# Routing numbers that travel inside the slot rows, in a vision transformer with a mixture of experts on one core

## The chip, the cores and the metric

The kernel runs on one core of a Trainium2 chip, as one launch. The metric is the device time of the whole launch in microseconds (us). The three timed runs of the kernel before lie between 3236.18 and 3242.58 us, with a median of 3239.3 us. The profile is a further execution of the same program.

A core has five engines with queues of their own: PE (TensorE, matrix products), DVE (VectorE), ACT (ScalarE), POOL (GpSimd) and SP (SyncE, which here only starts transfers). They wait for each other through semaphores. Sixteen DMA engines move data between DRAM and the on-chip memory.

## The reference

Sixty-four images of 224 x 224 become 197 tokens of 128 values each (196 patches and a class token). Two transformer blocks, one attention block of another kind and a mixture of eight experts follow, with a layer norm after each of the last two. Cut to what matters here:

```python
h = _L0_tok_ref(x, ...)                    # patches, 2 transformer blocks, rmsnorm
h = _layernorm(h + _L0_attn_ref(h, ...))   # attention on -(q-k)^2
h = _layernorm(h + _L0_ffn_ref(h, ...))    # the experts

def _L0_ffn_ref(x, ln_g, ln_b, w_r, b_r, W1, b1, W2, b2):
    h = (x - mu) * jax.lax.rsqrt(var + LN_EPS) * ln_g + ln_b
    logits = jnp.einsum('btd,ed->bte', h, w_r) + b_r
    topk_vals, topk_idx = jax.lax.top_k(logits, 2)
    gates = jax.nn.softmax(topk_vals, axis=-1)
    hid = jax.nn.gelu(jnp.einsum('nd,edf->nef', hf, W1) + b1, approximate=False)
    expert_stack = jnp.einsum('nef,efd->ned', hid, W2) + b2
    gathered = jnp.take_along_axis(expert_stack, idx_flat[:, :, None], axis=1)
    return x + jnp.sum(gathered * gates_flat[:, :, None], axis=1).reshape(B, T, d)
```

Each of the 12,608 tokens needs two of the eight experts, so there are 25,216 pairs of a token and an expert. Each expert has a hidden layer of 512.

## The kernel before

The work runs in three stages.

**Stage 1** takes each image through everything up to the routing. Tokens are handled as two halves of 99 (`HT`). Every step of an image has a name (`patch0`, `q0`, `values1`, `place`, `send3` and so on). The function `plan` holds a list of all steps with an engine, a duration, a due time and the steps that must come first. It plays the five queues forward, always takes the ready step that is due first, and so writes down the order of each engine. That order is fixed in the program. The four-score groups (`duo`) are its heartbeat: 768 of them, one in four of an attention window. When an image is done, DVE works out for each half and each choice the row ("slot") that the token gets in its expert's region of the DRAM table `slot_x` (`count`, `place`, `number`). POOL then scatters with indirect DMAs (`send`, lines 712 to 726): for each half and each choice one scatter of the token's 128 values into `slot_x`, and one of the pair's number into a second table, `slot_pair`, with one integer per slot. That makes `SENDS` = 8 scatters per image. The tables are prepared beforehand: `slot_pair` is filled with numbers of unused rows, and `slot_x` is cleared piece by piece (`clear_rows`), since regions are only partly filled.

**Stage 2** works through 58 blocks of 512 slots, each of one expert. `work` holds for every block its expert and its first row, so SP must load these from the on-chip memory into registers (`value_load`) before it can start a transfer. For block n, PE transposes the rows (`turn_tokens`), multiplies by the first weight in three passes of split numbers (`hidden`) and by the second weight (`results`). PE's order is turn n+1, hidden n, results n-1. DVE splits the tokens (`low_tokens` n+1) and the first weight (`split_w1` n+1), then adds the bias to the results (`copy_results` n-1). POOL scatters each result to its pair's row in `pair_rows`, four indirect DMAs per block, with the pair numbers in `eidx` as addresses. All of stage 2 has two buffers of each kind. SP's loop for block n (lines 644 to 665) waits in this order and starts in this order: the rows of block n+2 (once n is transposed), the first weight of block n+1, called w1 below (once the activation of n-1 is done), the second weight of n, w2 (once the results of n-2 are copied), and the pair numbers of n (`load_numbers`, once the scatters of n-2 have landed, `y_stored`, since they read the same `eidx`).

**Stage 3** reads each token's two results from `pair_rows`, weighs and adds them, applies the layer norm and writes the output.

The rows below name instructions by line: L1605 and L1607 are `split_w1`, L1598 and L1600 `low_tokens`, L1614 `copy_results`, L1226 `turn_tokens`, L1218 `hidden`, L1247 `results`, L751 the scatters of results, L725 the scatters of stage 1, L615/L616 the load of rows, L620/L621 the load of pair numbers, L629 the load of an expert's number and L742 the end of stage 1 on POOL.

## Time and profile before

| | |
|---|---|
| median of 3 timed runs | 3239.3 us |
| profiled execution, its own time | 3231.96 us |
| its span, first to last instruction | 3230.1 us |
| granted TensorE clock, mean over the span | 0.946 of 2.4 GHz |
| stage 1 | 0 to about 2590 us |
| stage 2 | about 2600 to 3124 us |
| stage 3 | 3124 to 3230 us |
| busy over the span | PE 88%, DVE 71%, ACT 53%, POOL 33% |

The profiled execution's own time is 1.9 us above its span, and 7.3 us below the median. Busy shares are averages over three stages with different limits, so each stage has to be read by itself. Durations are in us unless marked ns. A row of the chain of waits is a piece of work on the path that ended last, with its start and its length.

### The profile page before, as it was taken

The numbers are of one execution on the slowest core, as the hardware profiler recorded it, in microseconds if no ns is written. First come the engines' busy times: TensorE is split into PE (matmuls) and PEld (weight loads), VectorE is DVE, ScalarE is ACT, GpSimd is POOL, SyncE is SP. The second block draws the span as 40 slices with busy tenths as digits, with TensorE's granted clock in tenths as the row PEclk, the third lists the DMA queues.
The fourth block names the chain that finished last, engine by engine and source line by source line (L and its number), as shares of the span: only waits on it lengthen the run. The fifth ranks groups of instructions, "written<-read, shape, count | busy, mean of one in ns | idle before, by whom it ended". The sixth has DMA issues, their size and how long they took to land. (4 is left out here: it accounts for less than half of the span.)

```text
span 3230.1 us, 81449 instructions
## 1 busy us (share of the span) xinstructions
PE 2838.1 (88%) x30566; PEld 2388.2 (74%) x30566; DVE 2307.2 (71%) x7195; ACT 1702.9 (53%) x3425; POOL 1059.2 (33%) x1134
## 2 busy tenths in 40 slices
PE   6899999999999999999999999999998568888840
PEld 5688778878877887887887788788787457777740
DVE  4688878878888878887888888788787433333348
ACT  2455555555555555555555555565565234334334
POOL 0033333333333333333333333333333334444430
PEclk8899999999999999999999999999999589999985
DMA  5021222112112212211111211222100134444448
GB/s 168 3 46 45 45 49 58 44 44 46 45 44 45 46 44 47 60 44 45 45 45 44 46 45 45 46 52 54 45 9 9 27 112 125 129 125 132 125 149 238
DMA packets 165977, 211.22 MB, mean 65 GB/s; under 512 B 33168, under 2 KB 115344, under 8 KB 165520
## 3 DMA queue, kind: packets, MB, share of 16 engines
q1 hardware_dynamic: 136176, 171.82, 20.7%
q0 software_dynamic: 25856, 28.32, 3.0%
q10 hardware_dynamic: 3616, 6.46, 0.7%
q8 instruction: 235, 3.85, 0.6%
q14 instruction: 94, 0.77, 0.1%
HBM read 111.93 MB, written 94.53 MB: 64 GB/s over the span
## 5 line engine op out<-in xcount | busy, mean ns | idle before, releaser
L1366 DVE TENSOR_REDUCE nm<-scores 99x4 f32<-99x788 f32 x768 | 749.2, 976 | 103.4 <-PE scores L1015 100.6
L812 ACT ACTIVATE ptw<-scoresT 99x792 f32<-99x792 f32 x768 | 634.2, 826 | 241.5 <-PE scoresT L1027 227.1
L710 POOL TENSOR_TENSOR rn<-ms,minus_half 99x2 f32<-99x2 f32 (+1 forms) x384 | 310.6, 811 | 1278.8 <-DVE ms L1314 829.9
L725 POOL DMA_INDIRECT slot_pair<-toku,slotu x256 | 253.5, 990 | 413.5 <-DVE toku L1500 341.0
L1027 PE MATMUL scoresT<-q_lo,k_lo 32*99 32x198 f32 x3072 | 341.4, 266 | 8.5 <-DVE nm L1366 3.1
L1120 PE MATMUL misc<-hT,wp 128*115 128x198 f32 x1536 | 342.2, 362 | 3.9 <-DVE hT L1331 3.9
L1015 PE MATMUL scores<-k_lo,q_lo 32*99 32x198 f32 (+1 forms) x3072 | 341.1, 267 | 0.0
L751 POOL DMA_INDIRECT pair_rows<-ptw,eidx x232 | 241.8, 1042 | 292.4 <-DVE ptw L1614 235.7
L1082 PE MATMUL misc<-ptw,va 99*32 99x198 f32 (+1 forms) x6144 | 307.2, 340 | 29.5 <-DVE q_hi L1386 17.2
L1027 PE MATMUL scoresT<-q_hi,k_hi 32*99 32x198 f32 x2048 | 270.3, 293 | 60.7 <-DVE nm L1366 45.7
L990 PE MATMUL misc<-hT,wp 128*128 128x198 f32 x1536 | 320.5, 341 | 1.2 <-DVE hT L1334 0.7
L770 ACT ACTIVATE sq<-xT 128x198 f32<-128x198 f32 x384 | 141.2, 368 | 290.2 <-DVE xT L1409 220.9
L1120 PEld LDWEIGHTS misc<-hT,wp 128*115 128x115 f32 x1536 | 272.4, 195 | 18.7 <-DVE hT L1331 7.7
L1027 PEld LDWEIGHTS scoresT<-q_lo,k_lo 32*99 32x99 f32 x3072 | 239.3, 163 | 56.9 <-issue 23.9
L725 POOL DMA_INDIRECT slot_x<-hmr,slotu x256 | 252.0, 984 | 78.0 <-issue 78.0
L1027 PEld LDWEIGHTS scoresT<-q_hi,k_hi 32*99 32x99 f32 x2048 | 172.0, 161 | 142.7 <-DVE nm L1366 83.5
L1082 PEld LDWEIGHTS misc<-ptw,va 99*32 99x32 f32 (+1 forms) x6144 | 196.1, 111 | 101.9 <-issue 59.5
L1015 PE MATMUL scores<-k_hi,q_hi 16*99 16x198 f32 x2048 | 271.2, 294 | 0.0
L990 PEld LDWEIGHTS misc<-hT,wp 128*128 128x128 f32 x1536 | 253.7, 192 | 18.6 <-issue 6.9
L1605 DVE CAST ew_hi<-wp 128x512 fp32r<-128x512 f32 x58 | 24.8, 427 | 306.5 <-DMA wp<-in_experts 306.5
L827 ACT ACTIVATE thw<-misc 115x198 f32<-115x198 f32 x384 | 129.4, 337 | 209.2 <-PE misc L1120 208.4
L1015 PEld LDWEIGHTS scores<-k_lo,q_lo 32*99 32x99 f32 (+1 forms) x3072 | 235.9, 163 | 0.0
(167 smaller groups left out, 6281.1 us busy)
## 6 DMA issues: line engine op xcount, KB each, us to landing
slot_x<-zeros SPq DMA_DIRECT2D x64, 788.0 KB, 9.4
imgs<-in_img SPq DMA_DIRECT2D x64, 594.0 KB, 5.5
wp<-in_experts SPq DMA_DIRECT2D x58, 320.0 KB, 3.9
imgs<-slot_x SPq DMA_DIRECT2D x60, 256.0 KB, 2.7
wp<-in_experts SPq DMA_DIRECT2D x59, 258.0 KB, 2.9
ptw<-pair_rows SPq DMA_DIRECT2D x24, 512.0 KB, 4.9
stream_rows<-srows SPq DMA_DIRECT2D x64, 99.0 KB
thw<-stream_rows ACTq DMA_DIRECT2D x24, 256.0 KB, 3.9
```

The source lines that it names most:

```text
L710: pool.tensor_tensor(rn[s][:, 0:width], ms[s][:, 0:width], minus_half[:, 0:width], ALU.pow).then_inc(rn_ready[s], 1)
L725: pool.indirect_dma_start(out=dst, out_offset=bass.IndirectOffsetOnAxis(ap=slotu[s][0:rows, n:n + 1], axis=0), in_=src, in_offset=None).th ...
L751: pool.indirect_dma_start(out=pair_rows, out_offset=bass.IndirectOffsetOnAxis(ap=eidx[k][:, c:c + 1], axis=0), in_=ey[k][:, c, :], in_offs ...
L770: act.activation(sq[s][:, :], xT[s][:, :], ACT.Square).then_inc(sq_ready[s], 1)
L812: act.activation(pt[m % 2][:, 2 * p:2 * p + 2, :, :], both_heads(scoresT_all), ACT.Exp, scale=SCALE).then_inc(exp_done, 1)
L827: act.activation(th[s][:, int(step[5]), :], ps[0:FP, 0:TP], ACT.Tanh, scale=0.5).then_inc(th_ready[s], 1)
L990: mm = pe.matmul(ps[:, g * TP:(g + 1) * TP], w(f"{name}_{a}")[:, g * D:(g + 1) * D], hT[s][:, :], start=True, stop=True)
L1015: mm = pe.matmul(scores[e][0:HT, k * TP:(k + 1) * TP], q[s][r:r + rows, g, k * HT:(k + 1) * HT], key[s][r:r + rows, g, :], start=(part == ...
L1027: mm = pe.matmul(scoresT[e][0:HT, k * TP:(k + 1) * TP], key[s][r:r + HK, g, k * HT:(k + 1) * HT], q[s][r:r + HK, g, :], start=(part == 0), ...
L1082: mm = pe.matmul(ps[32 * j:32 * j + 32, g * TP:(g + 1) * TP], va[s][0:rows, k, 4 * g + j, :], pt[m % 2][0:rows, 4 * g + j, k, :], start=(k ...
L1120: mm = pe.matmul(ps[0:FP, k * TP:(k + 1) * TP], w(f"{name}_{l}")[:, f * FP:(f + 1) * FP], hT[s][:, :], start=True, stop=True)
L1366: dve.tensor_reduce(nm[m % WIDE][:, :, p // 2, j:j + 2, HD].rearrange("p k e -> p e k"), both_heads(scores_all)[:, :, :, 0:T], AX.X, ALU.m ...
```

## The change

A slot's row grows from 128 to 136 values (`ROW`). The eight new ones hold, for each expert, where the result goes if this expert computes it: the address of the token's first choice in the column of the first expert, and that of the second choice in all others. So the same 136 values can be sent to both slots of a token, `slot_pair` is gone, and there are 4 scatters per image. In stage 2 the addresses come with the rows. DVE loads the block's expert number into a register, picks that column (`take_numbers`) and keeps it in `kept`; an empty slot has zero there, and the maximum with `spill` turns it into an unused row. `copy_results` turns `kept` into the integers `eidx` just before it makes the results. SP no longer loads pair numbers and no longer waits for `y_stored` in its loop. It waits for `idx_taken` before it starts the rows, because the new rows overwrite the column that DVE reads. Clears are 200 rows of 136 values for each expert, from 100 partitions. `plan` subtracts a number from the table `EARLIER` from a step's due time, by the kind of step.

```diff
-SENDS = 8
+SENDS = 4
...
+ROW = D + EXPERTS
+CLEAR_PARTS = 100
+SPILL = 2 * BLK
...
+EARLIER = {
+    "add1": -1950, "biased": -450, "divide0": 4300, "divide1": -2600, "divide2": 850, "down0": -4450, "gate0": -4650,
+    "gate1": 5500, "glu0": 700, "k1": 300, "k_copy0": -750, "k_copy2": -850, "logits": 800, "max": 3500, "mean0": -50,
+    "mean4": -4450, "patch1": -400, "place": -1800, "q0": 200, "q1": -1900, "q2": -2050, "recip1": 2550, "root0": 3950,
+    "rows": 1050, "scaled0": -1250, "slots": 450, "sum3": 900, "sum4": 850, "turn1": 850, "v2": -5500,
+}
...
+def kind_of(key):
+
+    if key[0] in ("duo", "max", "exp", "split", "turned", "lift"):
+        return key[0]
+    return key[1][:-1] if key[1][:3] in ("glu", "tan", "gat") else key[1]
...
     def step(key, engine, busy, due, after, takes=(), ends=()):
+        due -= EARLIER.get(kind_of(key), 0)
         steps[key] = (engine, busy, due, [x for x in after if x is not None], takes, ends)
...
-    slot_x = nc.dram_tensor("slot_x", [all_slots, D], F32, kind="Internal").ap()
-    slot_pair = nc.dram_tensor("slot_pair", [all_slots, 1], U32, kind="Internal").ap()
-    pair_rows = nc.dram_tensor("pair_rows", [2 * pairs + all_slots, D], F32, kind="Internal").ap()
+    slot_x = nc.dram_tensor("slot_x", [all_slots, ROW], F32, kind="Internal").ap()
+    pair_rows = nc.dram_tensor("pair_rows", [SPILL + 2 * pairs, D], F32, kind="Internal").ap()
...
-        hmr = each("hmr", [HT, 2, D])
+        hmr = each("hmr", [HT, 2, ROW])
...
-        no_pair = ptw[1][:, 0:all_slots // 128].bitcast(U32)
+        empty = sb("empty", [CLEAR_PARTS, 2, ROW])
...
+                first = n * 2 * CLEAR_PARTS
+                sp.dma_start(regions[:, first * ROW:(first + 2 * CLEAR_PARTS) * ROW].rearrange("e (p n) -> p e n", p=CLEAR_PARTS),
+                             empty[:, :, :].rearrange("p r d -> p (r d)")[:, None, :].to_broadcast([CLEAR_PARTS, EXPERTS, 2 * ROW])
+                             ).then_inc(rows_cleared[n % CLEARS], 16)
...
@@ -614,12 +630,6 @@
 
                 row = sp.value_load(work[0:1, 1, block], min_val=0, max_val=all_slots - BLK)
                 sp.dma_start(exr[k], slot_x[bass.ds(row, BLK), :].rearrange("(p c) d -> p c d", p=128)).then_inc(x_loaded[k], 16)
-
-            def load_numbers(block, k):
-
-                row = sp.value_load(work[0:1, 1, block], min_val=0, max_val=all_slots - BLK)
-                sp.dma_start(eidx[k][:, :], slot_pair[bass.ds(row, BLK), :].rearrange("(p c) o -> p (c o)", p=128)
-                             ).then_inc(idx_loaded[k], 16)
...
             for k in range(2):
-                load_numbers(slice(k, k + 1), k)
-            for k in range(2):
                 sp.wait_ge(turned, k + 1)
+                sp.wait_ge(idx_taken[k], 1)
                 load_rows(slice(k + 2, k + 3), k)
             sp.wait_ge(act_done, EC)
             load(0, expert_of(slice(2, 3)), 0, E1, w1_loaded[0])
...
                     turns = sp.snap(it * 2 + (k + 3))
                     chunks = sp.snap(it * (2 * EC) + (k + 2) * EC)
                     done = sp.snap(it * 2 + (k + 3))
-                    sent = sp.snap(it * (16 * BC) + 16 * BC)
+                    taken = sp.snap(it + 2)
 
                     wait_apart(sp, turned, turns)
+                    wait_apart(sp, idx_taken[k], taken)
                     load_rows(bass.ds(it * 2 + (k + 4), 1), k)
 
                     wait_apart(sp, act_done, chunks)
@@ -659,14 +669,12 @@
 
                     wait_apart(sp, y_ready, done)
                     load(k, e, E1, E2, w2_loaded[k])
-                    wait_apart(sp, y_stored[k], sent)
-                    load_numbers(bass.ds(it * 2 + (k + 2), 1), k)
...
                 if piece == 0:
-                    if i == 0:
-                        pool.wait_ge(table_cleared, 16)
                     pool.wait_ge(slot_step[s], (i // SLOTS + 1) * SLOT_STEPS)
                     pool.wait_ge(rows_cleared[i % CLEARS], 16 * (i // CLEARS + 1))
                     drained(pool, (i, "rows"))
-                n = piece // 2
-                k = n // 2
+                k = piece // 2
                 rows = T - HT if k else HT
-                src, dst = (hmr[s][0:rows, k, :], slot_x) if piece % 2 else (toku[s][0:rows, n:n + 1], slot_pair)
                 pool.indirect_dma_start(
-                    out=dst, out_offset=bass.IndirectOffsetOnAxis(ap=slotu[s][0:rows, n:n + 1], axis=0), in_=src, in_offset=None
+                    out=slot_x, out_offset=bass.IndirectOffsetOnAxis(ap=slotu[s][0:rows, piece:piece + 1], axis=0),
+                    in_=hmr[s][0:rows, k, :], in_offset=None
                 ).then_inc(slots_sent[s], 16)
...
-                    wait_apart(pool, idx_loaded[k], it * 16 + 16)
+                    wait_apart(pool, idx_ready[k], it + 1)
...
                 dve.tensor_copy(slotu[s][:, :], slotf[s][:, :])
-                dve.tensor_copy(toku[s][:, :], tokf[s][:, :]).then_inc(slot_step[s], 1)
+                dve.scalar_tensor_tensor(
+                    out=hmr[s][:, :, D:ROW], in0=oneh[s][:, :, :].rearrange("p (k c) e -> p k c e", c=2)[:, :, 0, :],
+                    scalar=-float(pairs), in1=tokf[s][:, :, None].to_broadcast([HT, 2, EXPERTS]), op0=ALU.mult, op1=ALU.add
+                ).then_inc(slot_step[s], 1)
...
                 if pair is not None or k >= 2:
                     dve.wait_ge(y_stored[k % 2], same(pair, k, 16 * BC, -16 * BC))
+                dve.wait_ge(idx_taken[k % 2], same(pair, k, 1))
+                dve.tensor_copy(eidx[k % 2][:, :], kept[k % 2][:, :]).then_inc(idx_ready[k % 2], 1)
                 dve.tensor_tensor(ey[k % 2], y_bank[k % 2][:, :].rearrange("p (c n) -> p c n", c=BC),
                                   eb2[k % 2][:, None, :].to_broadcast([128, BC, D]), ALU.add).then_inc(y_ready, 1)
 
+            def take_numbers(pair, k):
+
+                block = slice(k, k + 1) if pair is None else bass.ds(pair * 2 + k, 1)
+                e = dve.value_load(work[0:1, 0, block], min_val=0, max_val=EXPERTS - 1)
+                dve.wait_ge(x_loaded[k % 2], same(pair, k, 16))
+                if pair is not None or k >= 2:
+                    dve.wait_ge(idx_ready[k % 2], same(pair, k, 1, -1))
+                dve.tensor_tensor(kept[k % 2][:, :], exr[k % 2][:, :, bass.ds(e + D, 1)].rearrange("p c o -> p (c o)"),
+                                  w("spill")[:, k % 2 * BC:(k % 2 + 1) * BC], ALU.max).then_inc(idx_taken[k % 2], 1)
+
...
             with dve.Fori(0, blocks // 2 - 2) as it:
                 for k in (3, 4):
                     low_tokens(it, k + 1)
                     split_w1(it, k + 1)
                     copy_results(it, k - 1)
+                    take_numbers(it, k + 1)
...
-    put("token", np.concatenate([t + (c * 2 * images + k * images + s) * HT for s in range(SLOTS) for k in range(2) for c in range(2)], 1))
+    put("token", np.concatenate([t + SPILL + (2 * images + k * images + s) * HT for s in range(SLOTS) for k in range(2)], 1))
     put("inv", np.full((128, 1), 1.0 / D, np.float32))
+    put("spill", np.arange(128, dtype=np.float32)[:, None] * (2 * BC) + np.arange(2 * BC, dtype=np.float32)[None, :])
```

**SP in stage 2.** One block's part of SP's loop, from the load of rows to the last transfer. `imgs` holds the rows, `wp` the weights (516 columns are w1, 640 are w2). Before (the wait for `turned` stands a few rows earlier):

```order
L616 ISA
L616 DMA imgs<-slot_x 128x512
L536 REGISTER_ALU
L625 ISA [waits act_done]
L625 DMA wp<-in_experts 128x516
L625 ISA [waits y_ready]
L625 DMA wp<-in_experts 128x640
L620 ISA [waits y_stored1]
L620 TENSOR_LOAD work
L620 ISA x2
L621 REGISTER_ALU
L621 DMA eidx<-slot_pair 128x4
```

And now:

```order
L631 ISA [waits turned,idx_taken1]
L631 TENSOR_LOAD work
L631 ISA x2
L632 ISA
L632 DMA imgs<-slot_x 128x544
L552 REGISTER_ALU
L635 ISA [waits act_done]
L635 DMA wp<-in_experts 128x516
L635 ISA [waits y_ready]
L635 DMA wp<-in_experts 128x640
```

The last five rows, with the wait for the scatters, are gone. A wait for `idx_taken` now stands ahead of the rows, and w1 and w2 are queued behind it.

**DVE in stage 2.** One block's part of DVE's loop. `ex` are tokens, `ew` the first weight, `ptw<-misc` the results. Before:

```order
L1598 TENSOR_SCALAR ex_full<-scores,wp 128x512 [waits tokens_high]
L1600 TENSOR_TENSOR ex_lo<-ex_full,ex_hi 128x512 [waits tokens_full]
L1605 CAST ew_hi<-wp 128x512 [waits w1_loaded1]
L1607 TENSOR_TENSOR ew_lo<-wp,ew_hi 128x512 [waits w1_high]
L1610 REGISTER_ALU
L1614 TENSOR_TENSOR ptw<-misc,wp 128x512 [waits y_stored1,y_full]
```

And now:

```order
L1604 TENSOR_SCALAR ex_full<-scores,wp 128x512 [waits tokens_high]
L1606 TENSOR_TENSOR ex_lo<-ex_full,ex_hi 128x512 [waits tokens_full]
L1611 CAST ew_hi<-wp 128x512 [waits w1_loaded1]
L1613 TENSOR_TENSOR ew_lo<-wp,ew_hi 128x512 [waits w1_high]
L1621 CAST eidx<-kept 128x4 [waits idx_taken1,y_stored1,y_full]
L1622 TENSOR_TENSOR ptw<-misc,wp 128x512
L1628 ISA
L1628 TENSOR_LOAD work
L1628 ISA x2
L1632 ISA [waits idx_ready1,x_loaded1]
L1632 TENSOR_TENSOR kept<-imgs,wp 128x4
```

Between the split of the weight and the results stands the conversion of the addresses. Behind the results stand a register load and the pick of the column.

**POOL at the end of stage 1.** The last sends; `hmr2` and `toku2` belong to image 62, `hmr3` and `toku3` to image 63, and `rn3<-ms3` is the inverse root that image 63's routing waits for. Before:

```order
L725 DMA slot_pair<-toku2,slotu2 103424x1
L725 DMA slot_pair<-toku3,slotu3 103424x1
L725 DMA slot_x<-hmr2,slotu2 103424x128
L725 DMA slot_x<-hmr3,slotu3 103424x128
L725 DMA slot_pair<-toku3,slotu3 103424x1
L725 DMA slot_x<-hmr3,slotu3 103424x128
L725 DMA slot_pair<-toku3,slotu3 103424x1
L725 DMA slot_x<-hmr3,slotu3 103424x128
L725 DMA slot_pair<-toku3,slotu3 103424x1
L725 DMA slot_x<-hmr3,slotu3 103424x128
```

And now:

```order
L717 TENSOR_TENSOR rn2<-ms2,minus_half 99x4
L728 DMA slot_x<-hmr2,slotu2 103424x136 x3
L717 TENSOR_TENSOR rn3<-ms3,minus_half 99x4
L728 DMA slot_x<-hmr2,slotu2 103424x136
L728 DMA slot_x<-hmr3,slotu3 103424x136 x4
```

Image 63 has four scatters behind its own routing instead of eight, and of image 62 only one is left behind the inverse root.

**PE in the middle of stage 1.** The place where image 26 is finished. `scores` and `scoresT` are the four-score groups, `misc<-wp,xT1` the token rows and logits of image 26, `misc<-hT0` a projection of image 30, `misc<-wp,rn` the spreading of an inverse root. Before:

```order
L1027 MATMUL scoresT<-q_lo4,k_lo4 99x198 x2
L1015 MATMUL scores<-k_lo3,q_lo3 99x198 x2
L969 MATMUL misc2<-wp,sq2 99x96 x2
L969 MATMUL misc2<-wp,ysq2 99x96 x2
L1148 MATMUL misc0<-wp,xT1 99x128 x2
L1157 MATMUL misc1<-wp,xT1 99x8 x2
L969 MATMUL misc3<-wp,sq1 99x96 x2
L1027 MATMUL scoresT<-q_hi4,k_hi4 99x198 x2
L1015 MATMUL scores<-k_hi3,q_hi3 99x198 x2
L1027 MATMUL scoresT<-q_lo4,k_lo4 99x198 x2
```

And now:

```order
L1114 MATMUL misc1<-aT2,wp 128x198
L993 MATMUL misc0<-hT0,wp 128x198 x2
L983 MATMUL misc2<-wp,rn2 128x99 x4
L1030 MATMUL scoresT<-q_hi4,k_hi4 99x198 x2
L1018 MATMUL scores<-k_hi3,q_hi3 99x198 x2
L1030 MATMUL scoresT<-q_lo4,k_lo4 99x198 x2
L1018 MATMUL scores<-k_lo3,q_lo3 99x198 x2
L1030 MATMUL scoresT<-q_hi4,k_hi4 99x198 x2
L1018 MATMUL scores<-k_hi3,q_hi3 99x198 x2
L1030 MATMUL scoresT<-q_lo4,k_lo4 99x198 x2
```

The projection of image 30 (`hT0`) now stands ahead of a score group in which image 26's last steps are still to come. Before, that projection came after image 26's token rows and logits. The instructions are the same; their neighbours are others. PE's order is unchanged in the first 40 planned steps and all but unchanged in the last 40 (two swaps of neighbours).

## Rows read from the trace of the kernel before

**Rows 1.** The page, first line.
```profile
span 3230.1 us, 81449 instructions
```

**Rows 2.** Windows of the middle of stages 1, 2 and 3; busy us, counts.
```profile
core 0: us, PE busy (x) PEld busy (x) DVE busy (x) ACT busy (x) POOL busy (x), PEclk, DMA share, GB/s
200.00:2400.00 2200.00, 2102.51 (x24755) 1765.34 (x24748) 1797.82 (x5701) 1287.44 (x2680) 726.51 (x799) 0.99 0.20 46
2640.00:3080.00 440.00, 369.81 (x2414) 325.70 (x2413) 157.66 (x250) 176.51 (x251) 209.92 (x200) 0.97 0.41 127
3124.00:3230.00 106.00, 0.00 (x0) 0.00 (x0) 85.39 (x446) 49.26 (x125) 0.00 (x0) 0.50 0.80 237
```

**Rows 3.** Waits of PE, 200 to 2200 us: us, times, longest.
```profile
PE scoresT L1027 <- DVE nm L1366: 35.3, 53, 0.8
...
PE misc L980 <- POOL rn L710: 4.6, 20, 0.2
```

**Rows 4.** Waits of SP, 2640 to 3080 us.
```profile
SPq L537 <- DMA pair_rows<-ptw,eidx: 180.5, 50, 4.2
```

**Rows 5.** Waits of DVE, 2640 to 3080 us.
```profile
DVE ew_hi L1605 <- DMA wp<-in_experts: 276.0, 50, 6.7
```

**Rows 6.** Chain of waits, one turn of it in stage 2: start, us, what.
```profile
2808.81 2.78 DMA pair_rows<-ptw,eidx
...
2811.76 0.27 SPq L620
...
2812.47 0.33 SPq L621
...
2814.61 0.33 SPq L615
...
2815.39 0.34 SPq L616
...
2816.07 3.02 DMA wp<-in_experts
...
2819.12 0.44 DVE ew_hi L1605
...
2820.19 0.69 DVE ptw L1614
...
2821.76 1.16 POOL pair_rows L751
...
2825.98 3.60 DMA pair_rows<-ptw,eidx
```

**Rows 7.** The page, DMA issues: count, KB each, us to landing.
```profile
imgs<-slot_x SPq DMA_DIRECT2D x60, 256.0 KB, 2.7
```

**Rows 8.** All scatters of results: duration ns min/median/max, first and last start.
```profile
L751 POOL DMA_INDIRECT pair_rows<-ptw,eidx x232: 956/962/1476, 2621.1 to 3121.6; - x116
```

**Rows 9.** PE's instructions of one block, in order of time.
```profile
2818.19 0.65 PE L1226 MATMUL scores<-wp,imgs 128*128 128x128 f32 x4
2820.40 0.49 PE L1218 MATMUL scoresT<-ex_hi,ew_hi 128*128 128x512 f32 x1 [1.56 <-DVE ew_lo L1607]
...
2823.27 3.73 PE L1247 MATMUL misc<-wp,ptw 128*128 128x128 f32 x32
2826.84 0.60 PE L1226 MATMUL scores<-wp,imgs 128*128 128x128 f32 x4
```

**Rows 10.** DVE at the end of stage 1, in order of time.
```profile
2575.08 0.16 DVE L1500 CAST toku<-tokf 99x4 uint32<-99x4 f32 x1
...
2581.99 0.21 DVE L1583 TENSOR_TENSOR work<-of_row,wp 1x58 uint32<-1x58 f32 x1
```

**Rows 11.** Chain of waits at the end of stage 1.
```profile
2579.12 1.27 POOL slot_x L725
...
2587.30 0.96 POOL slot_x L725
2588.26 1.69 issue
...
2590.38 5.95 POOLq L742
```

51 lines of the change are left out of this document (23 added, 28 removed).

## The prediction

> **What bounds the kernel now.** I read the windows by stage first, then the waits of each stage, then the chain of waits. The profiled execution took 3231.96 us with a span of 3230.1 us [rows 1], 7.3 us below the median of 3239.3 us.
>
> In the middle of stage 1 PE is busy 2102.5 of 2200 us, 96%, and DVE 82% [rows 2]. So PE sets the pace, and all that could be regained there is PE's idle time, 97.5 us. The reader is to see that POOL is hardly in it: PE's waits for POOL's inverse roots are 4.6 us in 2000, against 35.3 us for DVE's maxima [rows 3].
>
> In stage 2 nothing is full: PE is busy 369.8 of 440 us, POOL 48%, DVE 36%, the DMA engines 41% [rows 2]. In these 440 us there are 50 blocks (50 waits of a kind, rows 4 and 5), which is 8.80 us each, and PE needs 369.8 / 50 = 7.40 us of it. What ends last is seen in the waits. SP waits for landed scatters in every block, 180.5 us in all [rows 4], and DVE waits in every block for w1, 276.0 us in all [rows 5]. The chain joins the two [rows 6]. A block's last scatter starts at 2808.81 and lands at 2811.59. Only then does SP load the pair numbers (2812.47), reach the rows (2815.39) and start w1 (2816.07). DVE's split begins at 2819.12, the results follow at 2820.19, POOL's scatters at 2821.76, and the last of those starts at 2825.98. That is 17.17 us for a loop that spans two blocks, since SP waits for the scatters of block n-2. Stage 2 is thus bound by SP standing behind the scatters, with w1 queued behind it.
>
> Stage 3 is DMA work (80% share, rows 2), reads the same bytes as before, and I leave it at its 106 us.
>
> **Stage 2: what goes.** The wait for the scatters leaves SP, and with it the load of pair numbers. The two-block loop is open. POOL is no bound: from results to its next group it needs 0.88 us, then 4.22 us to the start of its fourth scatter and 0.96 us for that one [rows 6, 8], 6.1 us a block. The landing of the scatters, 8.8 us behind the results, is still needed by the results two blocks later, over 14 us on.
>
> **Stage 2: what comes.** SP now waits for DVE's pick of the column ahead of the rows, and w1 and w2 stand behind that wait on SP. DVE does the pick of block n after the results of n-2, and those after the split of w1 of n-1. So there is a new loop of one block: pick, rows, w1, split, results, pick. Its terms:
> - DVE's semaphore to SP, SP's register load, start of the rows: 0.17 from landing to L620 plus 0.78 from L615 to L616 [rows 6], 0.95.
> - Rows to w1 on SP: 0.68. From w1's start to DVE's split: 3.05. From split to results: 1.07 [rows 6].
> - Conversion of the addresses, 128x4: the trace has 99x4 at 0.16 [rows 10], so 0.16. The results: 0.69 [rows 6].
> - DVE's register load. No DVE row shows one. Below is the bare load on SP, 0.27 to 0.33; above is 2.14 us, all that SP does from L621 to L615, two loads and a transfer's start among it. The nearest row is the 0.78 from L615 to L616, one load and its register work, and I take that [rows 6].
> - The pick, 128x4: 0.16 again.
>
> The sum is 0.95 + 0.68 + 3.05 + 1.07 + 0.16 + 0.69 + 0.78 + 0.16 = 7.54 us a block.
>
> PE's own loop is near it. In one block at full clock the transposes take 0.65 us and the products 6.44 us (2820.40 to 2826.84), 7.09 us without a wait [rows 9]; the mean of 7.40 us holds a granted clock of 0.97 of 2.4 GHz [rows 2]. The token split is hidden in the wait for w1 (276.0 / 50 = 5.5 us per block, rows 5). I take 7.54 us. The next thing late would be the rows: started some 2.5 us after the results and landing in 2.7 us [rows 7], they have about 2 us to spare before PE's next transpose but one.
>
> From the first to the last group of scatters there are 57 steps in 500.5 us less 4.2 for the last group's own scatters, 8.71 us each [rows 8, 6]. The gain is 57 x (8.71 - 7.54) = 67 us. The ends are 57 x (8.71 - 7.09) = 92 us, if PE alone is left, and with DVE's load at 2.14 us a loop of 8.90 us, 11 us lost.
>
> **A rule on the rows' length.** Rows of 544 B start off every round address, and they go ahead of w1 in one queue; today 256 KB land in 2.7 us [rows 7] and w1 in 3.02 [rows 6]. The Trainium skill ("DMA: Bandwidth & Descriptors", How a descriptor splits into AXI transactions) says that a descriptor not starting on a 256 B boundary is fetched from the boundary below, so that bytes are paid for and dropped. It speaks against this change, and no row here has such a start. As a mechanism of this kernel: 6% more bytes and about as much again dropped are 12% of 2.7 us, 0.3 us on w1's landing if the two share the engines fully. The loop is then 7.84 us and the gain 50 us. I hold it less likely, since the DMA engines are only 41% busy in this stage [rows 2] and a share of each landing time is no transfer.
>
> **End of stage 1.** POOL's sends follow each other every 1.27 us or so (0.96 plus 0.3) up to 2588.26, after which come 1.69 and 5.95 us of closing [rows 11]. Image 63's numbers are ready at 2575.24 [rows 10]. Four scatters of 1.27 us from there end near 2580.5, so 7.7 us go. DVE's block table is done at 2582.20 [rows 10], well before POOL would have closed (2580.5 + 8.1), so nothing takes its place.
>
> **Middle of stage 1.** Four sends per image leave POOL, worth at most the 5 us that PE waits there. DVE trades one small conversion for one small product, 0.16 for about as much. The clears and the longer rows lie beside PE's work on DMA engines that are 20% busy [rows 2]; if that cover went, POOL's sends would wait, not PE. The new order is the unknown part. It changes neighbours only, all durations stay, and it acts on 97.5 us of idle time. I take 5 us gained for order and POOL together, and as ends 30 us gained (a third of the idle time) and 25 lost. Beginning and first steps are unchanged: 0.
>
> **Sum.** 67 + 7.7 + 5 = 79.7 us off 3231.96 is 3152.3 us for an execution like the profiled one. With the 7.3 us between it and the median, that is 3159.6; I say 3159 us.
>
> **The rivals.**
> - *The pick loop is longer.* DVE's register load or w1 behind longer rows makes it 7.9 to 8.5 us. For it: two terms have no row of their own, and each block passes DVE, SP and DMA in series. Against it: every other term is copied from the chain. At 8.2 us the gain is 29 us, the time 3239.3 - 29 - 12.7 = 3197 us. The rule on alignment alone gives 3176 us.
> - *PE becomes the bound, or the new order also helps.* At 7.09 us per block and the same rest: 3239.3 - 92 - 12.7 = 3134.6 us; with 30 us in stage 1 instead of 5, 3134 us too. For it: less idle time in stage 2 may lift the clock from 0.97. Against it: the pick loop is 0.4 us longer than that.
> - *Slower: the new order starves PE in stage 1.* Place: 200 to 2400 us. PE's order is fixed, so each step that stands too early for its input holds the scores behind it, and DVE at 82% has little room to catch up. One point of PE's time there costs 22 us. It decides from 3.4 points, when PE's idle share passes from 4.4% to about 8% and eats the 75 us of the other terms; at 10% the time is 3239.3 - 74.7 + 123 = 3288 us. Against it: due times move by at most 5.5 us in the planner's figures, less than half of its window of 12.4 us, and PE's present waits are short (0.8 us at most for DVE's maxima, rows 3).
> - *Nothing much changes*: DVE's load near 2 us puts the pick loop at 8.7 us, or SP's turn is late for another reason; 3226 to 3239 us.
>
> **Numbers.** The forecast has 0.62, with 3143 to 3178 us as its own range (a pick loop of 7.3 to 7.75 us, stage 1 within 10 us either way of my term). PE-bound or a better order, below 3143: 0.14. The longer pick loop, 3178 to 3226: 0.15 (0.05 of it for the rule on alignment with something beside it). Nothing: 0.03. Slower: 0.06. The measurement can tell 0.2% of this kernel, about 6.5 us, so faster has 0.90, same 0.03 and slower 0.07. The range of 3125 to 3195 us leaves out about 0.05 below and 0.15 above.
>
> **What would show it.** In stage 2 of the changed kernel SP's waits for scatters must be gone, its longest wait is for DVE's pick, and the interval between blocks is 7.3 to 7.8 us with PE over 93% busy. DVE's wait for w1 falls from 5.5 us to about 3. If it is PE that waits for nothing, the second rival is right; if the time from pick to rows is over 1 us, or from results to pick over 1 us, the first. Stage 1 must end 8 us sooner by POOL, and PE's busy share in its middle stays at 95 to 97%. The forecast is wrong if the blocks stay above 8 us, or if stage 1's idle share leaves that band.

## The result, and the profile after

The changed kernel takes 3015.7 us (median of 4 runs, 3010.18 to 3020.97) against 3240.3 us for the kernel before on the same chip (4 runs, 3236.18 to 3242.58). The ratio is 0.931, with an interval of 0.9285 to 0.9331. I had forecast 3159 us and at least 3125. The profiled span fell from 3230.1 to 3008.3 us, by 221.8 us. Where it fell, read between four instructions that both traces have:

| stretch | before | after | change | forecast |
|---|---|---|---|---|
| start to POOL's closing row, stage 1 | 2590.4 | 2469.9 | -120.5 | -12.7 |
| closing row to first scatter of results | 30.7 | 29.2 | -1.5 | 0 |
| first to last scatter, stage 2 | 500.5 | 399.7 | -100.8 | -67 |
| last scatter to the end, stage 3 | 108.5 | 109.5 | +1.0 | 0 |

The head of the page after, which answers to [rows 1]:

```profile
span 3008.3 us, 81247 instructions
PE 2753.0 (92%) x30566; PEld 2372.8 (79%) x30566; DVE 2329.4 (77%) x7312; ACT 1710.1 (57%) x3425; POOL 788.2 (26%) x877
```

The windows of the changed kernel, which answer to [rows 2]. Columns are the stretch, its length, each engine's busy time and instructions, PE's granted clock, the DMA share and GB/s:

```profile
core 0: us, PE busy (x) PEld busy (x) DVE busy (x) ACT busy (x) POOL busy (x), PEclk, DMA share, GB/s
200.00:2200.00 2000.00, 1952.61 (x23529) 1680.27 (x23528) 1713.31 (x5417) 1231.72 (x2548) 475.35 (x542) 1.00 0.17 51
2510.00:2890.00 380.00, 376.17 (x2628) 343.29 (x2626) 186.59 (x378) 187.25 (x269) 211.62 (x218) 1.00 0.52 162
```

In the 2000 us of the middle of stage 1 PE idles for 47.4 us, and the granted clock is 1.00. In stage 2 PE idles for 3.8 of 380 us, where it idled for 70 of 440. The scatters of the results, all of stage 2 in one row (duration of the shortest, the median and the longest in ns, first and last start in us), answer to [rows 8]:

```profile
L755 POOL DMA_INDIRECT pair_rows<-ptw,eidx x232: 962/967/1444, 2499.1 to 2898.8; - x116
```

That is 399.7 us less 3.8 for the last group's own scatters, over 57 steps: 6.95 us a block instead of 8.71. SP's wait for scatters [rows 4] is gone. Two waits of the changed kernel between 2520 and 2880 us answer to [rows 4, 5] (who waits <- for whom: us in total, times, longest):

```profile
SPq L553 <- DVE kept L1632: 148.4, 51, 3.4
```

The first is SP's, the next is DVE's, in the same columns:

```profile
DVE ew_hi L1611 <- DMA wp<-in_experts: 155.9, 52, 3.6
```

SP now waits for DVE's pick. DVE waits 3.0 us a block for w1 instead of 5.5. The chain of waits of the changed kernel (start, duration, what) has two kinds of turn. The first block below is held by PE alone, the second goes through DVE's pick; they answer to [rows 6].

```profile
2609.23 1.37 PE misc L1221 x6
2610.60 3.57 PE misc L1250 x32
2614.17 0.44 PE scores L1229 x4
...
2656.70 1.64 PE scoresT L1221 x6
2658.34 1.37 PE misc L1221 x6
2659.71 3.58 PE misc L1250 x32
2663.63 0.34 DVE ptw L1622
2664.00 0.19 DVEq L1628
2664.48 0.17 DVE kept L1632
2664.82 0.27 SPq L631
2665.53 0.34 SPq L632
2666.22 3.52 DMA wp<-in_experts
2669.76 0.47 DVE ew_hi L1611
2670.26 0.70 DVE ew_lo L1613
2671.08 1.65 PE scoresT L1221 x6
```

From products to products (L1250 x32) a block of PE's alone takes 6.75 us (2603.85 to 2610.60). The path shown below it spans two blocks: PE's products at 2659.71, DVE's results and pick, the rows, w1, its split, and PE's next but one first product at 2671.08. Over all blocks the step is 6.75 us at the shortest, 7.65 at the longest and 6.95 in the mean. The granted clock of the stage rose from 0.97 [rows 2] to 1.00. POOL's end of stage 1 answers to [rows 11]:

```profile
2467.12 0.97 POOL slot_x L728
2468.09 1.35 issue
2469.87 4.66 POOLq L746
```

Image 63's numbers are ready at 2462.98 and the last send ends at 2468.09, 5.1 us later. It was 2575.24 to 2588.26, 13.0 us. So 7.9 us go here, forecast 7.7. What is left, 120.5 - 7.9 = 112.6 us, came out of stage 1 ahead of its end, for which I had said 5. Read by the step that turns an image's slot numbers into integers on DVE, 11.1 us of it lie ahead of the fifth image (314.5 us before, 303.4 after), 97.4 us in the 56 images behind it (to 2474.4 and 2365.9), and 3.8 us in the last three.

### The profile page after: what moved, and what is told of

The parts are those of the page before. It is cut to its first block and busy times, and to the rows that moved or that the text cites. A ratio compares the mean times of both kernels' runs of the same rounds, so it can differ in the third digit from the quotient of the medians.

```text
span 3008.3 us, 81247 instructions
## 1 busy us (share of the span) xinstructions
PE 2753.0 (92%) x30566; PEld 2372.8 (79%) x30566; DVE 2329.4 (77%) x7312; ACT 1710.1 (57%) x3425; POOL 788.2 (26%) x877
## 5 line engine op out<-in xcount | busy, mean ns | idle before, releaser
L1123 PE MATMUL misc<-hT,wp 128*115 128x198 f32 x1536 | 314.7, 343 | 1.1 <-DVE hT L1334 1.1
L993 PE MATMUL misc<-hT,wp 128*128 128x198 f32 x1536 | 302.5, 334 | 1.2 <-DVE hT L1337 0.7
L755 POOL DMA_INDIRECT pair_rows<-ptw,eidx x232 | 225.8, 973 | 206.0 <-DVE ptw L1622 148.5
L1123 PEld LDWEIGHTS misc<-hT,wp 128*115 128x115 f32 x1536 | 247.1, 181 | 27.8 <-issue 19.2
L993 PEld LDWEIGHTS misc<-hT,wp 128*128 128x128 f32 x1536 | 261.2, 192 | 2.8 <-DVE hT L1337 1.0
L1085 PEld LDWEIGHTS misc<-ptw,va 99*32 99x32 f32 (+1 forms) x6144 | 206.1, 111 | 58.8 <-issue 29.2
L1250 PEld LDWEIGHTS misc<-wp,ptw 128*128 128x128 f32 x1856 | 216.2, 192 | 5.0 <-DMA wp<-in_experts 0.3
L1250 PE MATMUL misc<-wp,ptw 128*128 128x128 f32 x1856 | 216.7, 275 | 0.1
```

Of the source, the lines that this page charges most:

```text
L755: pool.indirect_dma_start(out=pair_rows, out_offset=bass.IndirectOffsetOnAxis(ap=eidx[k][:, c:c + 1], axis=0), in_=ey[k][:, c, :], in_offs ...
L993: mm = pe.matmul(ps[:, g * TP:(g + 1) * TP], w(f"{name}_{a}")[:, g * D:(g + 1) * D], hT[s][:, :], start=True, stop=True)
L1085: mm = pe.matmul(ps[32 * j:32 * j + 32, g * TP:(g + 1) * TP], va[s][0:rows, k, 4 * g + j, :], pt[m % 2][0:rows, 4 * g + j, k, :], start=(k ...
L1123: mm = pe.matmul(ps[0:FP, k * TP:(k + 1) * TP], w(f"{name}_{l}")[:, f * FP:(f + 1) * FP], hT[s][:, :], start=True, stop=True)
L1250: mm = pe.matmul(ps, hid[k % 2][:, f, c * D:(c + 1) * D], ew2[k % 2][:, f, :], start=(f == 0), stop=(f == EC - 1))
```

## The experiments

All ratios are to the kernel before, with its interval.

**Is it the POOL or the order?** First I took the two parts of stage 1's change apart.

`s1_old_order`: the changed kernel, with the plan made as before. 3116.8 us (3115.42 to 3118.16), ratio 0.963 (0.9605 to 0.9662).

```diff
+PLAN_SENDS = 8
-EARLIER = { "add1": -1950, ... "v2": -5500 }
+EARLIER = {}
...
-                else:
-                    send(i, n_of(step))
+                elif n_of(step) % 2:
+                    send(i, n_of(step) // 2)
```

> The changed kernel with the order of every engine exactly as planned before (no table, eight sends in the plan); POOL skips every second send, so it issues 4 scatters per image in the old places. Theory 'order': stage 1's 112 us came from the new order, so this runs at about 3016 + 112 = 3128 us. Rival 'POOL': they came from the four scatters that left POOL's queue, since the inverse roots stand behind fewer of them, so this stays near 3016 us.

`s1_no_table`: only the table is emptied, `EARLIER = {}`. 3115.9 us (3102.17 to 3129.64), 0.963 (0.9527 to 0.9735).

> The changed kernel with an empty table EARLIER, so the order is planned from four sends per image alone. Theory 'order': the table is what matters, about 3110 to 3128 us. Rival 'plan': planning with four sends is already enough to fill POOL's and so PE's gaps, below 3040 us.

Both came out as the theory 'order' had it, at 3117 and 3116 us, though the two runs of `s1_no_table` lie 27 us apart. The window 200 to 2200 us of the kernel before (columns as above), which answers to [rows 2]:

```profile
200.00:2200.00 2000.00, 1911.58 (x22493) 1606.23 (x22487) 1633.65 (x5176) 1170.31 (x2438) 660.70 (x726) 0.99 0.20 47
```

The same window of `s1_old_order`:

```profile
200.00:2200.00 2000.00, 1910.77 (x22529) 1606.90 (x22528) 1637.87 (x5200) 1172.72 (x2443) 455.09 (x520) 0.99 0.17 49
```

The same window of `s1_no_table`:

```profile
200.00:2200.00 2000.00, 1926.72 (x22384) 1634.68 (x22383) 1634.87 (x5156) 1170.45 (x2425) 453.77 (x518) 0.97 0.17 48
```

POOL's busy time fell from 660.7 to 455.1 us and PE's idle time stayed at 89 us. So halving the scatters gives the middle of stage 1 next to nothing by itself (4.4 us over 56 images), and the table gives about 100 us on top. The row of `s1_no_table` shows something else: PE idles less than in `s1_old_order` (73 against 89 us), yet runs fewer matmuls (22384 against 22529), at a lower clock.

`s1_pool_full`: the new order, each send with a second scatter beside it, of one value per token to a place that nothing reads. 3262.9 us (3252.1 to 3263.86), 1.008 (1.005 to 1.0104).

```diff
                 pool.indirect_dma_start(
+                    out=slot_y, out_offset=bass.IndirectOffsetOnAxis(ap=slotu[s][0:rows, piece:piece + 1], axis=0),
+                    in_=hmr[s][0:rows, k, D:D + 1], in_offset=None
+                ).then_inc(slots_sent[s], 16)
+                pool.indirect_dma_start(
```

> The changed kernel, same order, but each send also scatters one value per token into a table that nobody reads, so POOL issues 8 scatters per image again. Theory 'order': only the end of stage 1 gets longer, by 4 x 1.27 to 8 us, 3021 to 3026 us. Rival 'POOL': stage 1 falls back, towards 3128 us.

A wait of its PE between 200 and 2200 us (total, times, longest):

```profile
PE misc L989 <- POOL rn L719: 89.5, 49, 1.9
```

Neither expectation held: it costs 247 us. Four sends now take twice the 1.2 us for which each is planned, and POOL's inverse root stands behind them, for which PE now waits 1.8 us in each image. PE's granted clock from 200 to 2200 us falls to 0.95.

`s1_table_8`: the kernel before, with nothing but the table added to its planner. 3187.3 us (3184.79 to 3189.75), 0.984 (0.981 to 0.9878).

```diff
+EARLIER = { "add1": -1950, ... "v2": -5500 }
...
+        due -= EARLIER.get(kind_of(key), 0)
```

> The kernel before (eight scatters, number table, old stage 2) with the table EARLIER added to its plan. Theory 'order alone': the table works without the other changes, 3240 - 100 = 3140 us. Rival 'only together': the table was made for a POOL with four sends and brings little or harm with eight, 3220 us or more.

Its window 200 to 2200 us:

```profile
200.00:2200.00 2000.00, 1915.51 (x22991) 1613.79 (x22989) 1649.75 (x5300) 1186.59 (x2490) 674.23 (x743) 1.00 0.21 47
```

It lies between the two expectations. Against the same window of the kernel before, PE's idle time is about the same (84.5 and 88.4 us), but the clock is 1.00 instead of 0.99, and 22991 matmuls run instead of 22493, 2.2% more. The clock accounts for 1.4% of that (1.000 against 0.986, the next table). With the short sends the table gives 100 us, without them 49 to 53. The plan counts eight sends here, so this is a third order, neither that of the kernel before nor that of the changed one.

**The clock.** I then cut 200 to 2200 us into 100 windows of 20 us, in each trace:

| kernel | mean clock | busy share | matmuls | windows under 0.95 |
|---|---|---|---|---|
| before | 0.986 | 0.956 | 22827 | 14 |
| after | 1.000 | 0.976 | 23880 | 0 |
| s1_old_order | 0.987 | 0.955 | 22853 | 14 |
| s1_no_table | 0.969 | 0.963 | 22731 | 21 |
| s1_table_8 | 1.000 | 0.958 | 23343 | 0 |
| s1_pool_full | 0.953 | 0.934 | 21720 | 37 |
| s1_only_max | 0.971 | 0.964 | 22759 | 18 |
| s1_no_max | 1.000 | 0.976 | 23770 | 0 |

(The counts add up windows, and a matmul on a border counts twice.) Matmuls divided by clock times busy share lies between 24,225 (before) and 24,460 (after), 1% apart. The pace of stage 1 follows the product of the two to that 1%, and the change raised both: 0.976 / 0.956 = 1.021 by less idle time and 1.000 / 0.986 = 1.014 by the clock. An image takes 36.83 us instead of 38.57, which is 1.047, so the product doesn't hold all of it. Counted over the same 56 images in each trace, in us an image (the last column is PE's busy time less what the clock cost of it):

| kernel | time | PE idle | lost to the clock | busy, at full clock |
|---|---|---|---|---|
| before | 38.57 | 1.75 | 0.50 | 36.32 |
| s1_old_order | 38.49 | 1.74 | 0.49 | 36.27 |
| s1_table_8 | 37.83 | 1.62 | 0.08 | 36.13 |
| s1_no_table | 38.68 | 1.45 | 1.22 | 36.00 |
| after | 36.83 | 0.90 | 0.00 | 35.93 |

Of the 97.4 us that the 56 images gained, 47 us are idle time, 28 us the clock, and 22 us a shorter busy time for the same matmuls. What shortened it isn't shown.

What a dip is: four windows of 3 us of the kernel before.

```profile
1388.00:1391.00 3.00, 3.00 (x31) 2.66 (x30) 2.90 (x13) 2.66 (x6) 0.00 (x0) 1.00 0.00 0
1391.00:1394.00 3.00, 1.40 (x23) 0.87 (x21) 2.97 (x9) 1.42 (x3) 1.55 (x2) 1.00 0.02 5
1394.00:1397.00 3.00, 3.00 (x20) 2.75 (x21) 2.13 (x9) 1.06 (x2) 2.17 (x3) 0.52 0.07 17
1397.00:1400.00 3.00, 3.00 (x41) 2.18 (x39) 2.08 (x6) 0.78 (x3) 2.31 (x3) 0.91 0.07 17
```

PE's rows in the second of them, from the timeline (start, duration, what, and in brackets how long PE stood idle ahead of it and for whom):

```profile
1392.14 0.33 PE L1027 MATMUL scoresT<-q_hi,k_hi 32*99 32x198 f32 x2 [0.76 <-DVE nm L1366]
...
1392.98 0.38 PE L980 MATMUL misc<-wp,rn 99*128 99x99 f32 x2 [0.23 <-POOL rn L710]
1393.97 0.39 PE L1027 MATMUL scoresT<-q_hi,k_hi 32*99 32x198 f32 x2 [0.61 <-DVE nm L1366]
```

Two waits for DVE's maxima and one for POOL stand in 3 us. Behind them PE is busy without a gap, at 0.52 of full clock, which is the level of 1.2 GHz. The two windows lose 3 x 0.48 + 3 x 0.09 = 1.7 us that appear nowhere as idle time. DVE is busy 2.97 of these 3 us: its maxima stand behind other steps of the image. The dips of the kernel before recur about every 117 us, three images, over which its order repeats. They stand at 14 of the 17 such places from 236 to 2090 us. At the other three (352, 1046 and 1277 us) PE waits 0.76, 0.23 and 0.60 us in the same way, and the granted clock stays at 1.00. So waits that stand together can bring the clock down and don't always.

The changed kernel has one wait of PE left in an image. Its row from 200 to 2200 us (total, times, longest):

```profile
PE misc L1003 <- DVE q_hi L1389: 39.8, 54, 0.7
```

And those of `s1_no_table`, which has a second wait in every image, 2.1 us ahead of it:

```profile
PE misc L998 <- DVE q_hi L1384: 37.5, 51, 0.7
PE scoresT L1025 <- ACT ot L815: 24.6, 51, 0.5
```

The first wait alone, 0.74 us, never had a dip behind it. Behind the pair, 0.48 and 0.73 us, the clock fell in 19 places from 200 to 2300 us.

**Which entries of the table?** The waits in the dip suggested the entry that plans the maxima 3.5 us sooner. `s1_only_max` keeps only `"max": 3500`: 3111.1 us (3088.12 to 3134.06), 0.961 (0.9438 to 0.9779). `s1_no_max` is the opposite, all entries but that one: 3022.4 us (3022.29 to 3022.40), 0.934 (0.9308 to 0.9362).

```diff
-EARLIER = { "add1": -1950, ... "max": 3500, ... "v2": -5500 }
+EARLIER = { "max": 3500 }
```

> The changed kernel with a table of one entry, max 3500: DVE's maxima over the scores are due 3.5 us earlier in the plan, all else as planned without a table. In the kernel before, PE's largest waits were for these maxima, which stood behind an image's routing steps on DVE, and a clock dip followed such waits. Theory 'maxima': this entry carries most of the table's 100 us, 3040 us or less. Rival 'the whole table': no single entry does it, 3090 us or more.

> The changed kernel with the table without its entry max. Theory 'maxima': most of the gain is lost, 3090 us or more. Rival 'the whole table': most is kept, 3050 us or less.

The theory fell: that entry alone leaves the dips, and without it there are none. The two runs of `s1_only_max` lie 46 us apart, but even the lower one is 72 us above the changed kernel.

`s1_pe_entries` keeps the 14 entries of PE's steps, `s1_other_entries` the 16 of DVE, ACT and POOL, and `s1_two_entries` the two of PE with the largest numbers. The three tables in that order:

```diff
+EARLIER = {"down0": -4450, "glu0": 700, "k1": 300, "logits": 800, "patch1": -400, "q0": 200, "q1": -1900, "q2": -2050,
+           "rows": 1050, "slots": 450, "sum3": 900, "sum4": 850, "turn1": 850, "v2": -5500}
...
+EARLIER = {"add1": -1950, "biased": -450, "divide0": 4300, "divide1": -2600, "divide2": 850, "gate0": -4650, "gate1": 5500,
+           "k_copy0": -750, "k_copy2": -850, "max": 3500, "mean0": -50, "mean4": -4450, "place": -1800, "recip1": 2550,
+           "root0": 3950, "scaled0": -1250}
...
+EARLIER = {"v2": -5500, "down0": -4450}
```

> The changed kernel with only the 14 entries of the table that shift steps of PE (down0, glu0, k1, logits, patch1, q0, q1, q2, rows, slots, sum3, sum4, turn1, v2). Theory 'PE's order': they carry the gain, since PE's queue is the full one; clock 1.00 in the middle of stage 1 and 3040 us or less. Rival 'only as a whole': clock dips remain (0.97 to 0.99) and 3070 us or more.

> The changed kernel with only the 16 entries of the table that shift steps of DVE, ACT and POOL. Theory 'PE's order': little of the gain, 3080 us or more with dips. Rival 'DVE's order': PE waits for DVE's products above all, so these entries carry it, 3040 us or less.

> The changed kernel with only the two largest of PE's entries in the table, v2 -5500 and down0 -4450 (both due later). Theory 'few steps': PE's part of the table works through these, 3060 us or less and no clock dips. Rival 'only together': they leave the dips and 3090 us or more.

They took 3044.4 us (3039.67 to 3049.04, ratio 0.940, 0.9376 to 0.9428), 3135.6 us (3134.72 to 3136.45, 0.968, 0.966 to 0.9707) and 3121.6 us (3118.43 to 3124.84, 0.965, 0.9601 to 0.969). The window 200 to 2200 us of `s1_pe_entries`:

```profile
200.00:2200.00 2000.00, 1948.31 (x23297) 1660.24 (x23288) 1686.73 (x5368) 1219.98 (x2520) 473.21 (x539) 1.00 0.17 50
```

And of `s1_other_entries`:

```profile
200.00:2200.00 2000.00, 1904.85 (x22332) 1612.89 (x22333) 1626.12 (x5143) 1166.53 (x2419) 451.74 (x516) 0.98 0.17 48
```

PE's entries give 72 of the 100 us at a clock of 1.00, at 3044.4 us where their theory asked for 3040. The others alone gain nothing (20 us above `s1_no_table`, whose own runs lie 27 us apart), and the two largest alone give nothing. The waits tell what PE's entries do: the pair shown above for `s1_no_table` is also in `s1_only_max` and `s1_two_entries` (24.7 and 25.1 us for ACT's `ot`), which have dips, and the wait for `ot` is gone in `s1_pe_entries`, `s1_no_max` and the changed kernel, which have none.

**Does a bunched wait bring the clock down?** `s1_pe_held` takes the changed kernel, which has no dips, and lets PE wait in every third image until an earlier image's rows have been stored, 16 holds in all. 3050.5 us (3050.03 to 3051.04), 0.943 (0.9388 to 0.9463).

```diff
+                if step == "proj0" and i in range(12, 60, 3):
+                    pe.wait_ge(rows_stored[(i - 3) % SLOTS], ((i - 3) // SLOTS + 1) * 16)
```

> The changed kernel in which PE, at the step proj0 of every third image from 12 to 57 (16 times), waits until the stream rows of the image three before have landed, about 1.7 us later than it would go on. Nothing else is changed. Theory 'a bunched wait lowers the clock': behind most of the 16 holds stands a stretch at half clock, as in the kernel before, and each hold costs its own 1.7 us and about as much again, 16 x 3.4 = 54 us, 3070 us. Rival 'only the wait costs': the granted clock stays 1.00 in the middle of stage 1 and the time rises by 16 x 1.7 = 27 us or less, 3043 us or less.

The added wait (total, times, longest) from 200 to 2200 us:

```profile
PE misc L1114 <- DMA stream_rows<-srows: 17.9, 16, 1.6
```

Windows of 6 us around two of the holds:

```profile
1046.00:1052.00 6.00, 4.77 (x36) 4.19 (x38) 3.60 (x19) 3.35 (x10) 0.00 (x0) 0.73 0.07 20
1157.00:1163.00 6.00, 4.21 (x47) 3.52 (x46) 4.83 (x24) 3.88 (x10) 1.01 (x1) 1.00 0.07 18
```

PE's rows with a wait in these two stretches (start, duration, what, idle time ahead of it and for whom):

```profile
1046.18 0.65 PE L1003 MATMUL misc<-wp,hT 128*99 128x128 f32 x4 [0.74 <-DVE q_hi L1391]
1048.59 0.93 PE L1114 MATMUL misc<-aT,wp 128*128 128x198 f32 x2 [1.05 <-DMA stream_rows<-srows]
...
1159.37 0.65 PE L1003 MATMUL misc<-wp,hT 128*99 128x128 f32 x4 [0.73 <-DVE q_hi L1391]
1161.80 0.60 PE L1114 MATMUL misc<-aT,wp 128*128 128x198 f32 x2 [1.06 <-DMA stream_rows<-srows]
```

The holds were 1.12 us each in the mean, shorter than I had expected. None of them stands alone: each comes 2.4 to 3.0 us behind the changed kernel's own wait for `q_hi`, so about 1.8 us of idle time stand together. The holds cost 17.9 us of waiting, and 34.8 us of time, between the two expectations. Behind 8 of the 16 the granted clock fell (the first window above), behind the other 8 it did not (the second). The clock's loss summed over 200 to 2300 us is 18.8 us, 6.8 of it behind the longest hold (1.64 us); 17.9 + 18.8 = 36.7 us lies between the cost by the times (34.8) and by the spans (39.9). So an added wait of about 1 us behind another of 0.74 can cost twice its length, and whether it does isn't told by its length. Without a hold, the wait of 0.74 us never brought the clock down.

**Stage 2.** `s2_wait_kept` puts SP's wait for the scatters of block n-2 back, and nothing else. 3077.5 us (3074.32 to 3080.73), 0.951 (0.9477 to 0.9548), 62 us more than the changed kernel.

```diff
+                    sent = sp.snap(it * (16 * BC) + 16 * BC)
...
+                    wait_apart(sp, y_stored[k], sent)
```

> The changed kernel with SP's wait for the landed scatters put back at the end of its loop, without any load of pair numbers. Theory 'the wait': the two-block loop closes again without the 1.04 us of loading numbers, about 16.1 us per two blocks or 8.1 per block instead of 6.95, 57 x 1.1 = 65 us more, 3081 us. Rival 'the load': what cost time was the load of numbers itself and its small packets, so this stays within 10 us of 3016.

Its scatters in stage 2 (min/median/max ns, first and last start):

```profile
L757 POOL DMA_INDIRECT pair_rows<-ptw,eidx x232: 962/967/1466, 2504.9 to 2961.1; - x116
```

SP's wait for them from 2540 to 2880 us:

```profile
SPq L553 <- DMA pair_rows<-ptw,eidx: 167.1, 43, 5.9
```

7.94 us a block, and the old wait is back as the one that ends last. The rest up to 8.71 I put down to the load of numbers, which stayed out; it was not put back by itself.

`s2_three_loads` adds two of DVE's register loads to each block. 3059.3 us (3054.03 to 3064.47), 0.945 (0.9421 to 0.9475).

```diff
+                dve.value_load(work[0:1, 0, block], min_val=0, max_val=EXPERTS - 1)
+                dve.value_load(work[0:1, 0, block], min_val=0, max_val=EXPERTS - 1)
```

> The changed kernel with two more register loads of the block's expert on DVE ahead of the one it uses, in every block. Theory 'hidden load': one load runs beside the results instruction (0.6 us from that instruction's start to the pick, where my forecast had 0.78 for the load behind 0.69 for the results), so of three loads at 0.5 to 0.7 us each two stand in the open; the pick loop goes from 7.0 to about 8.1 us and the time up by 57 x 1.1 = 63 us, 3079 us. Rival 'loads cost nothing' : within 10 us of 3016.

Its scatters:

```profile
L755 POOL DMA_INDIRECT pair_rows<-ptw,eidx x232: 965/971/1479, 2501.1 to 2941.9; - x116
```

7.67 us a block, 0.72 more than 6.95. A load isn't cheaper than expected, though: with the register work behind it, the added ones follow each other on DVE's queue by 0.63 us (2607.84 and 2608.47, the pick's wait at 2609.10), and from the start of the results to the pick it is now 1.58 us at the shortest, where it was 0.60. The block grew by less than these 0.98 us because the pick loop by itself had been shorter than a block (6.51 us, see the account below). With the two loads it is 7.49 us and binds.

`s2_w1_first` starts w1 ahead of the rows on SP. 3005.7 us (3004.78 to 3006.71), 0.928 (0.9256 to 0.9311). `w1_first_again` is the same kernel in five rounds: 3007.7 us (3001.27 to 3012.52), 0.929 (0.9272 to 0.9309).

```diff
+                    wait_apart(sp, act_done, chunks)
+                    load(1 - k, e_next, 0, E1, w1_loaded[1 - k])
+
...
-                    wait_apart(sp, act_done, chunks)
-                    load(1 - k, e_next, 0, E1, w1_loaded[1 - k])
```

> The changed kernel with SP's loop turned: w1 is started ahead of the rows, so it no longer stands behind the wait for DVE's pick. Theory 'pick loop': of the 6.95 us per block 0.2 us is the pick loop's, seen as single blocks of 7.0 us beside others of 6.76; they go, 57 x 0.19 = 11 us less, 3005 us. Rival 'PE alone': the blocks stay at 6.95 us, 3016 us.

> The same kernel as s2_w1_first, timed in five rounds for an interval. Expected 3005 us, about 11 us below the changed kernel's 3015.7, ratio to before 0.928.

The scatters of `s2_w1_first`:

```profile
L755 POOL DMA_INDIRECT pair_rows<-ptw,eidx x232: 962/967/1225, 2504.3 to 2893.0; - x116
```

Its window of stage 2:

```profile
2516.00:2880.00 364.00, 364.00 (x2587) 337.69 (x2586) 183.23 (x374) 184.64 (x269) 213.87 (x216) 1.00 0.56 168
```

First to last scatter is 388.7 us, 11.0 less than in the changed kernel, 6.75 us a block, and PE waits for nothing in 364 us. So 6.75 us is PE's floor, and the theory 'pick loop' priced this edit rightly: w1 stands no longer behind DVE's pick. This is the fastest kernel of the study. In whole times the gain of about 8 us is hardly told from the changed kernel's own scatter (the intervals overlap); the trace shows it.

## Why the prediction was wrong

**Middle of stage 1: the step that failed.** "It changes neighbours only, all durations stay, and it acts on 97.5 us of idle time. I take 5 us gained for order and POOL together, and as ends 30 us gained ... and 25 lost." It gained about 112 us. Four things were wrong in it.

- The stock was too small. [Rows 2] show a granted clock of 0.99 in that stretch, and I read it as full. It is 0.986, and the half-clock stretches are inside the busy time. Idle share and clock together left 5.7% to gain (1 - 0.986 x 0.956), not 4.4%.
- "All durations stay" is false. The same four matmuls (L993) take 1.53 us behind the hold of `s1_pe_held` where the clock fell and 0.83 us where it didn't, and the order is one of the things that decide whether there are dips: `s1_no_table` and the changed kernel differ in nothing else.
- The bound of a third of the idle time had no row behind it. The new order took 46% of it (88.4 to 47.4 us in 2000).
- Idle time was taken for all that an order can change. Over 56 images it gave 47 of 97.4 us, the clock 28, and 22 came out of PE's busy time at full clock, which is open. Another 11 us came ahead of the fifth image, where the prediction had nothing.

The runs showed a coupling too. I had added "order" and "POOL" as separate small terms. In the middle of stage 1 (56 images) fewer scatters alone give 4 us (`s1_old_order`), the table alone 41 us (`s1_table_8`), both together 97 us. The new order with eight scatters in its places costs 247 us in the whole time (`s1_pool_full`). The rival "the new order starves PE" describes that last kernel well; what kept it from the changed one is the shorter sends.

**Stage 2: what went was right, what came was mis-sized.** Forecast 67 us, measured 100.8. That the wait for scatters had bound it is shown by `s2_wait_kept`, which gives back 62 us. The pick loop of 7.54 us that I had put in its place does not bind. Between 2515 and 2880 us of the changed kernel its terms are these, from start to start:

| step | forecast | 52 turns |
|---|---|---|
| pick to rows | 0.16 + 0.95 | 1.05 |
| rows to w1 | 0.68 | 0.68 |
| w1 to split | 3.05 | 3.03 (2.89 to 3.73) |
| split to conversion | 1.07 | 1.07 at the shortest |
| conversion to results | 0.16 | 0.07 |
| results to pick | 0.69 + 0.78 | 0.60 at the shortest |

That is 6.5 us, and the shortest turns from pick to pick take 6.51. The term that failed is results to pick, with 1.47 us for 0.60: I had added the whole results instruction and a register load of 0.78, but where the conversion follows straight behind the split, the load runs beside the split and is all but over when the results start (2656.31 to 2656.61 against 2656.55). Where DVE has waited for PE's products ahead of the conversion (28 of the 52 turns), the pick comes 0.84 to 0.99 us behind the results.

PE's floor, 7.09 in my working, is 6.76: I added whole times of transposes and products which overlap at their border. So the pick loop is the shorter of the two, and what lifts the mean to 6.95 is the path over two blocks that the chain shows, from PE's products over the pick and w1 to PE's products again. The turn shown has 14.38 us for two blocks (2656.70 to 2671.08), with 3.52 us for w1's landing. With the median of 3.03 from w1 to split instead of its 3.54 it would be 13.87, 6.94 a block. This last sum is an estimate. The rival "PE becomes the bound" priced stage 2 at 92 us and came nearer than the forecast, and the clock rose as it had allowed for; `s2_w1_first` shows the kernel that it describes.

**The rule on the rows' length.** By the Trainium skill ("DMA: Bandwidth & Descriptors", How a descriptor splits into AXI transactions), bytes ahead of a start that isn't aligned to 256 B are fetched and dropped; the prediction's estimate for this and the longer rows was 0.3 us on w1's landing. The profile's row of w1's load behind these rows (issues, KB each, median us from issue to landing):

```profile
wp<-in_experts SPq DMA_DIRECT2D x59, 258.0 KB, 3.0
```

It was 2.9 us before. In `s2_wait_kept` the 272 KB of rows land in 2.8 us where 256 KB landed in 2.7 [rows 7]. From w1's start to its split the median is 2.97 us before and 3.03 after. So this case shows at most 0.1 us for longer and unaligned rows together.

**The rest.** The end of stage 1 was right (7.9 us against 7.7), stage 3 within 1 us. Of what I had named as signs, SP's waits were gone and DVE's wait for w1 was 3.0 us as written. The sign of over 1 us from pick to rows was badly set: it measured 1.05 from start to start, where the copied terms already made 1.11, and the loop was shorter than forecast, not longer. The block interval (7.3 to 7.8) and stage 1's busy share (95 to 97%, measured 97.6) left their bands, on the good side.

**What stays open.** PE's 14 entries take away the wait for ACT's `ot` that stands 2.1 us ahead of the one for `q_hi`. Which of them does it isn't settled; the two largest don't, and neither does the maxima's entry. Nor is it settled what tells the waits that brought the clock down from like ones that didn't (8 of 16 holds, 14 of 17 places of the kernel before), nor why PE's busy time at full clock differs by 1% between orders of the same matmuls.

## What to carry to other kernels

Read the pace of a PE-bound stage as busy share times granted clock, in short windows, before pricing an edit to its order: the rounded clock of a long stretch hides dips that the idle time doesn't show. Then count over the same pieces of work in each trace, which shows what the product leaves out. A new order and a lighter engine aren't terms to be added, since the order was planned with the lengths that the edit changes; price them together or give the sum a wide range. Where a loop of waits is opened, work out PE's floor from one start to the next of the same instruction, not from a sum of busy times. And take a term from all its turns: the one turn of the chain shown above has 3.54 us from w1 to split, near the longest of 52, where the median is 3.03.

## What the runs showed of the hardware

- Short waits of PE that stand together were followed by 3 us and more at half clock, though PE was busy over 95% of the whole stage: 0.76, 0.23 and 0.61 us in the kernel before (14 of 17 places), 0.48 and 0.73 us in `s1_no_table`. A hold of 1.0 to 1.6 us behind a wait of 0.74 us did the same in 8 of 16 cases. The 0.74 us alone did it in none of 54. I had not expected idle times that short to matter.
- Matmuls divided by clock times busy share agreed within 1% over eight kernels of the same work.
- A register load on DVE (duration of the shortest, the median and the longest in ns in the row below) takes 0.31 us by the trace. With the register work behind it, one more in a row comes 0.63 us later (`s2_three_loads`). Where DVE's queue reached it while the split was still running, the pick began 0.60 to 0.75 us behind the start of the results instruction, which itself takes 0.68; where DVE had waited just before, 0.84 to 0.99 us:

```profile
L1628 DVEq TENSOR_LOAD <-work x58: 299/305/548, 2484.3 to 2879.4; - x58
```
